# A graph network of four layers: row gathers moved into the edge sort, and block numbers read from the list rows

**Profile.** One profiled execution on the slowest core, in us unless ns is written; L12 is line 12 of the kernel. 1 busy time (PEld: TensorE's weight loads), 2 busy tenths in 40 slices (PEclk: granted clock), 3 DMA queues, 4 the chain that ended last, 5 costly groups with the idle time before them and its releaser, 6 DMA issues. The chain is left out here.

```text
span 12961.2 us, 105933 instructions
## 1 busy us (share of the span) xinstructions
PE 2048.0 (16%) x7272; PEld 1358.7 (10%) x7272; DVE 6250.2 (48%) x20840; ACT 1599.7 (12%) x5546; POOL 8526.3 (66%) x8805
## 2 busy tenths in 40 slices
PE   8830000000001000000000000002111123333334
PEld 6630000000001000000000000001000012222223
DVE  9992333333344454545444444313222237777765
ACT  0000000000001000000000000001000014444443
POOL 0007467677775777777677777677777757777775
PEclk9855555555555555555555555555555555555555
DMA  0001223333321222222111211113222224444442
GB/s 11 0 14 39 25 27 27 26 28 28 27 27 22 32 35 34 33 35 34 26 29 28 30 29 29 25 26 75 51 51 51 51 71 107 107 108 107 107 101 63
DMA packets 1006515, 575.48 MB, mean 44 GB/s; under 512 B 757826, under 2 KB 855635, under 8 KB 1005953
## 3 DMA queue, kind: packets, MB, share of 16 engines
q0 software_dynamic: 307520, 409.04, 19.5%
q1 hardware_dynamic: 587723, 101.69, 4.8%
q10 hardware_dynamic: 111088, 63.12, 1.6%
HBM read 485.71 MB, written 87.37 MB: 44 GB/s over the span
## 5 line engine op out<-in xcount | busy, mean ns | idle before, releaser
L981 POOL DMA_INDIRECT got<-gat_tab,list x3280 | 3124.1, 952 | 1157.2 <-issue 971.1
L981 POOL DMA_INDIRECT got<-rel_tab,list x1640 | 1642.2, 1001 | 655.1 <-issue 451.9
L981 POOL DMA_INDIRECT got<-h_tab,list x1640 | 1569.7, 957 | 674.6 <-issue 487.3
L981 POOL DMA_INDIRECT got<-gcn_tab,list x1640 | 1561.6, 952 | 574.4 <-issue 492.0
L1764 DVE TENSOR_REDUCE chunk_sum<-got 128x64 f32<-128x256 f32 (+1 forms) x436 | 239.7, 550 | 1443.6 <-DMA got<-gcn_tab,list 1305.9
L1067 DVE TENSOR_TENSOR prod<-got,h 128x256 f32<-128x256 f32 (+1 forms) x436 | 180.2, 413 | 1308.4 <-DMA got<-h_tab,list 1203.0
L543 POOL DMA_INDIRECT info_tab<-info,rank_i x98 | 125.4, 1279 | 976.7 <-DVEq L520 947.1
L2285 PE MATMUL p_gate<-got,ident 128*128 128x256 f32 (+1 forms) x872 | 510.4, 689 | 1382.4 <-DVE gate L2122 1377.2
L1453 DVE COPY e<-top 128x4 f32 (+1 forms) x872 | 185.4, 213 | 1111.5 <-DMA got<-gat_tab,list 860.4
L1698 PE MATMUL p_t<-ident,hg 128*128 128x128 f32 x98 | 24.6, 429 | 3978.7 <-DVEq L1576 2014.2
L1629 ACT ACTIVATE p<-e 128x20 f32<-128x20 f32 (+3 forms) x872 | 185.4, 213 | 3651.5 <-DVE e L1472 3494.9
(11 more groups left out here) (433 smaller groups left out, 8085.3 us busy)
## 6 DMA issues: line engine op xcount, KB each, us to landing
own<-own_tab SPq DMA_DIRECT2D x436, 160.5 KB, 2.4
got<-gat_tab,list POOLq DMA_INDIRECT x3280
rel_tab<-rows ACTq DMA_DIRECT2D x98, 386.0 KB, 2.8
got<-h_tab,list POOLq DMA_INDIRECT x1640
got<-gcn_tab,list POOLq DMA_INDIRECT x1640
got<-rel_tab,list POOLq DMA_INDIRECT x1640
own_tab<-own ACTq DMA_DIRECT2D x98, 160.5 KB, 3.3
chunks_src<-rows_src SPq DMA_DIRECT2D x480, 4.5 KB
```

Source lines behind the costliest of these rows:

```text
L981: pool.indirect_dma_start(r.got[:, q, j, :], None, table, at(r.lists[s][:, c, j:j + 1]))\
```

**Old kernel.**

| what | us |
|---|---|
| median of 3 runs (12966.79 to 12970.97) | 12968.3 |
| the profiled execution | 12962.94 |
| its span, first to last instruction | 12961.2 |
| POOL busy | 8526.3 (66%) |
| DVE busy | 6250.2 (48%) |
| PE busy | 2048.0 (16%) |
| ACT busy | 1599.7 (12%) |

**Reference program.**

```
edge_index = jnp.stack([src, dst])
h = jnp.maximum(_layernorm(x, axis=-1), 0.0)
x = x + _L0_gnn_ref(h, src, dst, 12500)      # cosine attention over each node's edges by src
# three more layers follow: GAT, GCN, and one gated by edge type (all by dst)

def _L0_gnn_ref(H, row, col, num_nodes):
    norm = jnp.sqrt(jnp.sum(H * H, axis=1, keepdims=True))
    Hn = H / jnp.maximum(norm, EPS)
    scores = jnp.sum(Hn[row] * Hn[col], axis=1)
    m = jax.ops.segment_max(scores, row, num_segments=num_nodes)
    e = jnp.exp(scores - m[row])
    s = jax.ops.segment_sum(e, row, num_segments=num_nodes)
    attn = e / s[row]
    return jax.ops.segment_sum(attn[:, None] * H[col], row, num_segments=num_nodes)
```

**Patch.**

- The sort becomes two stages with the ranking between them. `count_edges` keeps the 66 compares and takes all 50 count turns. `rank_nodes` follows, and then `sort_edges` with the seven merges, in which DVE has no count turn between signal and wait.
- POOL scatters 49 of the 98 columns in `rank_nodes`, the other 49 in `sort_edges`. There SP then loads the ranked facts, and POOL gathers the 98 blocks' edges by dst and the 98 own rows, all in the same stage as the merges. `fetch_rows` is gone; its copies are three DVE operations at the head of `build_chunks`.
- `build_chunks` makes the dst lists first, beside POOL's 98 gathers by src, then the src lists.
- The first 14 blocks' lists are written by ACT in `load_weights`.
- The rows of the src lists have 5 numbers in place of 9 (no codes). In the cosine pass the whole row is loaded, and DVE reads the block numbers from it; SP's third DMA is gone there. The other passes keep it.
- Buffers are shared between stages (`k.xh`, `k.x_all`).

```diff
+def sort_edges(nc, k, s, info, rank_i):
+        @block.sync
+        def _(sp):
+            sp.wait_ge(scattered, 16 * (BLOCKS - TOLD))
+            sp.dma_start(k.info_r[:, :, :], k.info_tab[:, :].rearrange("(b p) c -> p b c", p=P)).then_inc(info_in, 16)
+            sp.wait_ge(in_order, 1)
+            sp.dma_start(k.by_src.rearrange("(p c) -> p c", p=P), keys[KEYS_END][:, :].bitcast(I32))\
+                .then_inc(keys_out, 16)
+            sp.wait_ge(keys_out, 16)
+        @block.gpsimd
+        def _(pool):
+            for j in range(TOLD, BLOCKS):
+                pool.indirect_dma_start(k.info_tab[:, :], at(rank_i[:, j:j + 1]), info[:, j, :], None)\
+                    .then_inc(scattered, 16)
+            pool.wait_ge(info_in, 16)
+            for b in range(BLOCKS):
+                pool.indirect_dma_start(k.wide_dst[:, b, :], None, k.at_dst.codes,
+                                        at(k.info_r[:, b, k.at_dst.column:k.at_dst.column + 1], axis=1))\
+                    .then_inc(wide_in, 16)
+            for b in range(BLOCKS):
+                pool.indirect_dma_start(k.xh[:, b * OWN:(b + 1) * OWN], None, k.own_h, at(k.info_r[:, b, 0:1]))\
+                    .then_inc(own_in, 16)
+            pool.wait_ge(wide_in, 16 * BLOCKS)
+            pool.wait_ge(own_in, 16 * BLOCKS)
+        @block.vector
+        def _(dve):
+            for size in range(LG_COLS + 1, LG_ALL + 1):
+                q = size - LG_COLS
+                s.turn_signs(ch, q - 1)
+                dve.sem_inc(to_turn, 1)
+                dve.wait_ge(taken, BANKS * (2 * q - 1))
...
@@ rank_nodes, POOL @@
-            for j in range(BLOCKS):
+            for j in range(TOLD):
@@ build_chunks @@
-            for w in made:
-                pool.wait_ge(w.first_ready, 1)
-                for b in range(BLOCKS):
-                    pool.indirect_dma_start(w.wide[:, b, :], None, w.lists.codes, at(w.first_i[:, b:b + 1], axis=1))\
-                        .then_inc(w.wide_in, 16)
+            for b in range(BLOCKS):
+                pool.indirect_dma_start(wide_src[:, b, :], None, k.at_src.codes,
+                                        at(k.info_r[:, b, k.at_src.column:k.at_src.column + 1], axis=1))\
+                    .then_inc(wide_in, 16)
+            fetched = k.xh[:, 0:BLOCKS * OWN].rearrange("p (b c) -> p b c", c=OWN)
+            ch.add(nc.vector.tensor_copy(h[:, :, :], fetched[:, :, 0:D]))
+            ch.add(nc.vector.tensor_copy(x[:, :, :], fetched[:, :, D:2 * D]))
+            ch.link(nc.vector.tensor_copy(k.size[:, :, :], fetched[:, :, 2 * D:OWN]))
@@ load_lists @@
+    if not blocks_apart:
+        return
     sp.wait_ge(r.meta_used, i + 1)
     sp.sem_inc(r.tick, 1)
-    sp.dma_start(r.meta[:, :], lists.chunk_tab[bass.ds(i * RING + part.base, RING), 0, CROW - 1:CROW]
+    sp.dma_start(r.meta[:, :], lists.chunk_tab[bass.ds(i * RING + part.base, RING), 0, lists.crow - 1:lists.crow]
+def listed_blocks(nc, eng, engines, r, i, last):
+    b = []
+    for s in range(STAGES):
+        eng.wait_ge(r.list_in[s], i * 16 + 16)
+        eng.sem_inc(r.tick, 1)
+        for c in range(PER_STAGE):
+            b.append(eng.value_load(r.lists[s][0:1, c, last:last + 1], min_val=0, max_val=BLOCKS - 1))
+    return b
@@ cosine_edges, DVE @@
-                b = turn_blocks(nc, dve, DVE, r, i)
+                b = listed_blocks(nc, dve, DVE, r, i, lists.crow - 1)
@@ load_weights @@
+        @block.scalar
+        def _(act):
+            write_blocks(nc, act, lists, 0, first_blocks, written)
+            act.wait_ge(written, written_before(act, lists, first_blocks, 4) * 16)
```

More of the change, by code:

```diff
@@ L295, in _ @@
                 for bit in range(size - 1, -1, -1):
-                    compare(keys[at][:, :], bit, size)
+                    s.compare(ch, bit, size)
                     n += 1
-                    while done < EARLY and done * 66 < n * EARLY:
+                    while done < 2 * TURNS_OF and done * 66 < n * 2 * TURNS_OF:
                         count_turn()
[L301 to L306, removed]
+            s.turn_signs(ch, 0)
             for bit in range(LG_COLS - 1, -1, -1):
-                compare(keys[at][:, :], bit, None)
+                s.compare(ch, bit, None)
                 n += 1
-                while done < EARLY and done * 66 < n * EARLY:
+                while done < 2 * TURNS_OF and done * 66 < n * 2 * TURNS_OF:
                     count_turn()
[L313 to L331, removed]
+            assert done == 2 * TURNS_OF
             dve.wait_ge(counted, 1)
@@ L335, in _ @@
                 ch.link(nc.vector.tensor_copy(k.deg[:, j, :], counts[j][:, :]))
[L337 to L345, removed]
         @block.tensor
@@ L790, in overflow @@
             def overflow(w):
-                rows = w.lists.rows
+                rows, x_row, last = w.lists.rows, w.x_row, w.lists.crow - 1
                 long_blocks = dve.value_load(w.lists.ctl_i[0:1, 2:3], min_val=1, max_val=BLOCKS)
@@ L2430, in gnn_program @@
         k.vec = {n: m.sb("v_" + n, [P, D]) for n in _VECS}
+        k.x_all = m.sb("x_all", [P, NC * D])
+        x = k.x_all[:, 0:BLOCKS * D].rearrange("p (b d) -> p b d", d=D)
+        h = m.sb("h", [P, BLOCKS, D])
+        k.size = m.sb("size", [P, BLOCKS, 1])
         constants(nc, k)
[L2432 to L2434 removed]
         with ExitStack() as ctx2:
[L2436 removed]
+            front = Mem(nc, ctx2)
+            k.xh = front.sb("xh", [P, NC * OWN])
+            k.wide_dst = front.sb("wide_dst", [P, BLOCKS, WIDE], I32)
+            k.info_r = front.sb("info_r", [P, BLOCKS, INFO], I32)
+            with ExitStack() as ctx3:
+                m3 = Mem(nc, ctx3)
+                s = Sorting(nc, m3)
+                info, rank_i = m3.sb("info", [P, BLOCKS, INFO], I32), m3.sb("rank_i", [P, BLOCKS], I32)
+                count_edges(nc, k, a, s, (x, h))
+                rank_nodes(nc, k, a, x, h, info, rank_i)
+                sort_edges(nc, k, s, info, rank_i)
             for lists, name in ((k.at_src, "src"), (k.at_dst, "dst")):
[L2438 to L2440 removed]
+                lists.rows = front.sb(f"rows_{name}", [P, BLOCKS, WCH, lists.crow], I32)
+            build_chunks(nc, k, x, h)
+            load_weights(nc, k, a, k.at_src, FIRST)
             first_layer(nc, k, x, h)
```

265 lines of the change are left out of this document (125 added, 140 removed).

**Effect.** The edit saved 0.95% of the run time.

The changed kernel takes **12842.1 us** (median of four runs, 12838.2 to 12855.5); the kernel before, run beside it, 12967.6 (12962.6 to 12971.0). The ratio is 0.9905, 95% interval 0.9892 to 0.9918: 125 us saved, where 86 were forecast (12882, range 12815 to 12945).

A forecast was written before the change was run, and what follows sets the result against it. POOL's front work was taken to be on the path, with POOL idle during the sort. Front -42 and cosine pass -44 sum to -86, off the median 12968.3: 12882, range 12815 to 12945.

The forecast's parts named there:

- `count_edges`: First stage: with 50 count turns among 66 compares PE becomes the bound; ends at 660, bounds 650 to 668.
- `rank_nodes`: Ranking takes 57.3, then SP's last table load and 76.1 wait, 139 in all, cover 49 scatters; barrier at 857.
- DVE's 328: In `sort_edges`, DVE's compares, sign changes and 14 bare exchanges: 202 + 53 + 10 + 63 = 328.
- POOL's 431: In `sort_edges`, POOL's 49 scatters and 196 gathers, held beside the sort, end at 431, making POOL the bound.
- a POOL DMA asks 0.13 after its start: Hold rule: it then waits for the one DVE operation running, needs 0.82 after it; the next starts 0.30 later.
- rival B: POOL starves in the sort, working only in exchanges and sign changes; `sort_edges` 567 in place of 431; total 13018 us; chance 0.07.
- `build_chunks`: Dst lists first, beside POOL's 98 gathers by src, then src lists: 237, to 1528; bounds 220 to 255.
- `load_weights`: ACT writes 14 blocks beside DVE's 37, taking 86 with the waits; to 1614, `cosine_open` at 1615.
- rival D: ACT takes twice SP's time for the 14 blocks (+83) in `load_weights`; total 12965 us, no change; chance 0.06.
- The 43: Cosine pass without SP's third DMA: recurrence over 96 turns gives 43, bounds 31 and 62; 106 of 149 list waits stay.
- step 3: `sort_edges`: POOL's 431 plus landing and barrier 3, to 1291; own range from -31 to +20.
- rival A: POOL is let in freely; `sort_edges` ends with DVE and the key write, 333 in place of 434; total 12781 us; chance 0.08.

The follow-up runs named there:

- e_told72: The changed kernel with 72 of the 98 scatters in the ranking stage and 26 in the sort stage, in place of 49 and 49: 12826.4 us.
- e_meta_kept: The changed kernel with the cosine pass's block numbers again from the separate third DMA, the rows of five numbers kept: 12888.8 us, ratio 0.9941.
- e_halves: The changed kernel with each full compare of the sort stage done as four operations on half the columns in place of two: 12808.1 us.
- e_apart: The changed kernel with the sort stage's overlap undone, POOL's 49 scatters and 196 gathers waiting until the sort is done: 13123.5 us.

**Why the prediction was right, and where its sizes were off.**

Each error below is the measured less the forecast length of the stage.

1. `count_edges`, **right, +1**: 660.8 for 660, with PE the bound and DVE waiting for it.
2. `rank_nodes`, **right in mechanism, +4**: the ranking took 57.3, SP's wait for `own_h` 75.5, and 49 scatters were covered. `e_told72` shows how near POOL is next.
3. `sort_edges`, **the term that failed: -60**. DVE's 328 was right (861.6 to 1188.7 is 327). POOL's 431 was 363.5. The step said that "a POOL DMA asks 0.13 after its start"; that figure was the difference of two lengths, 0.95 and 0.82, and neither row shows when a DMA asks, as both start deep inside an operation. Over operations with gaps of 0.05 it decides nearly everything: 426 or 361. Of the gathers, "114 gathers fit in the rest, at 1.9 each"; 167 fitted, one every 1.46. That one waits for one operation only and is then let in (against rival B) held in every one of the 50 held rows. That all the sort's operations are of one kind did not: the sign changes hold a DMA that starts just ahead of them. Two smaller terms: 10.3 idle for the facts, not 19, and 10.6 to the next stage, not 3. The last was there to read in the kernel before: its last `held` gather ends at 1647.7, and `cosine_open` starts at 1656.7:

```profile
1646.78 0.94 POOL L918 DMA_INDIRECT held<-own_h,node_r  x1 [0.30 <-issue]
```

4. `build_chunks`, **right, +6**: 243.4 for 237 (the step's own terms add to 238). The first copy of the fetched rows took 6.17, not 3.6, the second 3.41, and POOL's first gather, begun in the first of them, took 6.65; so the dst request waited 81.7 in place of 75.
5. `load_weights`, **right, -5**: ACT's 14 blocks took 78.6, the stage 82.5 for 87, and their end set its end; rival D falls.
6. The cosine pass, **+14**. The 43 for the numbers in the lists was right: 41 by `e_meta_kept`. What I didn't cost was that SP also writes narrower rows; I named their number, not their place in memory. They take some 14 back (`e_meta_kept` against a trace not taken beside it), and give 14 when they are set 32 bytes apart. DVE's four reads were said to lie "in gaps of 3 to 5 us before each gather lands"; in the short chunks they do not, which costs 8 and is inside the 41. Line 1157 on: the end is 2.5 nearer to the last gather of the pass than before (9067.7 against 9070.2), within the 10 allowed.

With decimals the errors add to 0.8 + 4.2 - 59.6 + 6.4 - 4.5 + 14.1 = -38.6: -86 forecast, -124.4 measured. The 60 lies outside step 3's own range, -31 to +20. That the time still fell inside the range is in part luck: with this error alone it would be 12822, below the forecast's own 12840 to 12930, and some 21 of the other errors brought it back to 12842; the wider 12815 to 12945 holds 12822 only because it was stretched toward rival A. Rival A's mechanism (POOL ends with DVE) is not what the changed kernel's trace shows, but its hold is nearer to A's 0 than to the forecast's 106 (431 less 325), and `e_halves` brings it down to 13.

**What to carry to other kernels.**

How well DMAs issued by POOL could be laid beside DVE's work hung here less on how busy DVE is than on the length of its operations against POOL's period: 1.2 against 1.25 cost 47 us over 245 DMAs, 0.69 cost 13, with more DVE work. When a cost comes from a replay, try the constant that no row gives at both of its ends, and put both results in the range; here one constant was worth 65 us. When a transfer is made smaller, look at where its rows fall in memory and at who waits for the write to land.

**What the runs showed of the hardware that I had not expected.**

- Beside the sort's two-input compares a POOL DMA is held only by the one that began before it, and by that one alone: 0.94 to 0.99 where the next starts 0.03 to 0.12 behind it, 1.96 to 2.00 where one of 1.22 began 0.05 to 0.09 ahead of it. Beside the sign changes and the two copies at the head of `build_chunks` this did not hold: five DMAs begun 0.03 to 0.05 ahead of a sign change ended 0.12 behind it, and the gather begun at 1239.37, in the first copy, ended at 1246.02, 3.4 behind that copy's end and 0.1 behind the second's. What tells these operations from the compares was not tried.
- Writes of 128 rows of 20 bytes, 20 apart, were waited for 34 to 41 times in 42 turns, 20 to 47 us in all, in the ten traces with the wait ahead of the lists; 32 apart 18 times, 5.4; rows of 36 bytes 15 times, 5.8 (one trace each).
- From POOL's last gather to the next stage pass 9 to 11 us (10.6 after and in `e_apart`, with no other engine at work; 9.0 before, where DVE's last copies end 6.9 ahead of the next stage).
- The same cosine pass takes 2168 on one chip, 2179 to 2182 on another and 2193 on a third (5 of it from gathers of 947 ns), while the front differs by 3.
